# Last attention of a four-layer kernel: two groups of four heads share 128 rows of context, with two output products and two spreads of the inverse sums

### Which function is being tuned?

```python
h = jnp.concatenate([x, latents], axis=1)                       # 512 keys
q = (latents @ q_w + q_b).reshape(b, k_len, NH, DH)
kv = (h @ kv_w + kv_b).reshape(b, p + k_len, NH, DH, 2)
kmat, v = (kv[..., 0], kv[..., 1])
attn = jnp.einsum('bkhd,bnhd->bhkn', q, kmat) / DH
attn = jnp.where(full_mask[:, None, None, :], attn, -jnp.inf)
attn = jax.nn.softmax(attn.astype(jnp.float32), axis=-1).astype(q.dtype)
attn_out = jnp.einsum('bhkn,bnhd->bkhd', attn, v).reshape(b, k_len, H)
attn_out = attn_out @ out_w + out_b + residual
out = rmsnorm(attn_out, postnorm_w)
out = jax.nn.gelu(out @ mlp_w1 + mlp_b1) @ mlp_w2 + mlp_b2
return out + residual
```

### Which lines change?

Head 2m keeps its values in the first 16 of the 32 rows of its tile, and head 2m + 1 in the last 16. The heads of the groups are renumbered (tile j of groups 2e and 2e + 1 holds heads 8e + 2j and 8e + 2j + 1), so that groups 0 and 1 accumulate into one set of 128 rows without padding, and groups 2 and 3 into a second. Inversion, widening, spread, normalisation and output product are done twice instead of four times, and the output weight is the plain one, not a padded one. The places of these steps in the order of TensorE and VectorE change with it.

```diff
@@ dve_values3
-                m = v.tensor_tensor(v3[:, TC * n + c, :, 0:HD], bank[:, c * E:(c + 1) * E].rearrange("p (h d) -> p h d", d=HD),
+                m = v.tensor_tensor(v3_quarters[:, TC * n + c, :, 0:4:3, :],
+                                    bank[:, c * E:(c + 1) * E].rearrange("p (m h d) -> p m h d", h=2, d=HD),
...
@@ pe_layer3
             def context(g, halves=(0, 1)):
+                half = g % 2
                 for kh in halves:
                     for p in range(2):
                         pe.wait_ge(*turned_out(f"{g}{p}{kh}"))
-                if g:
-                    pe.wait_ge(S("r_c"), g)
+                if g == 0:
+                    pe.wait_ge(*turns.emptied("k3c"))
+                if g == 1:
+                    pe.wait_ge(S("r_ri"), 1)
+                if g == 2:
+                    pe.wait_ge(S("r_c"), 1)
...
-                            m = pe.matmul(ps[HP * j:HP * (j + 1), 7, 0:P], v3[:, kc, HPG * g + j, :], pT3[g % 2][j // HALF][:, kc, j % HALF, :],
-                                          start=(kc == 0), stop=(kc == 3))
+                            m = pe.matmul(ps[HP * j:HP * (j + 1), 7, 0:P], v3[:, kc, head_of(g, j), :], pT3[g % 2][j // HALF][:, kc, j % HALF, :],
+                                          start=(half == 0 and kc == 0), stop=(half == 1 and kc == 3), skip_group_check=True)
...
             transposes("101")
-            pe.wait_ge(*turns.emptied("k3c"))
-            spread(0)
             transposes("110")
...
             transposes("111")
             context(0)
+            spread(0)
             transposes("200")
             transposes("201")
             scores(3)
             context(1)
-            spread(1)
             transposes("211")
             transposes("210")
...
             pe.matmul(bank[:, 0:E], ident[:, :], y, start=True, stop=False)
-            joined(0)
             transposes("301")
             transposes("300")
             context(2)
-            spread(2)
             transposes("310")
+            joined(0)
             transposes("311")
-            joined(1)
             context(3, (0,))
-            spread(3)
+            spread(1)
             context(3, (1,))
-            joined(2)
-            m = joined(3)
+            m = joined(1)
@@ act_layer3
-                    s.wait_ge(S("r_inv"), g - 1)
@@ dve_layer3
+            def inverted(e):
+                v.wait_ge(S("r_p"), HPG * (2 * e + 2))
+                v.reciprocal(inv3[e], sum3[e].rearrange("p j h -> p (j h)")).then_inc(S("r_inv"), 1)
+            def spread_out(e):
+                v.wait_ge(S("r_e_full"), e + 1)
+                v.tensor_copy(ri3[e], spread_bank3(e)).then_inc(S("r_ri"), 1)
+            def normed(e):
+                v.wait_ge(S("r_ri"), e + 1)
+                v.wait_ge(S("r_o_full"), 2 * e + 2)
+                v.tensor_tensor(ctx3[:, e, :], ps[:, 7, 0:P], ri3[e], ALU.mult).then_inc(S("r_c"), 1)
...
             key_out(bank, 0, 2).then_inc(S("r_k"), 1)
             turns.done(key_out(bank, 1, 3), "k3c")
-            inverted(0)
...
             largest(2, 1)
+            inverted(0)
             largest(2, 2)
...
             turned("200")
             spread_out(0)
+            largest(3, 0)
             normed(0)
-            inverted(1)
-            largest(3, 0)
             largest(3, 1)
             largest(3, 2)
             turned("211")
             largest(3, 3)
+            turned("300")
+            inverted(1)
+            turned("311")
             spread_out(1)
             normed(1)
-            inverted(2)
-            turned("300")
-            spread_out(2)
-            normed(2)
-            inverted(3)
-            turned("311")
-            spread_out(3)
-            normed(3)
```

More of the change, by code:

```diff
@@ L70 @@
     ('wq1', [P, EC * H2 * D2]), ('wo1', [P, H2 * E]), ('wq2', [P, EC * H2 * D2]), ('wo2', [P, H2 * E]),
-    ('fc1', [P, EC * F]), ('fc2', [P, FC * E]), ('l3_att', [P, 2 * EC * NH * HP + EC * E + NG * E]),
+    ('fc1', [P, EC * F]), ('fc2', [P, FC * E]), ('l3_att', [P, 2 * EC * NH * HP + 2 * EC * E]),
     ('l3_w1', [P, EC * F]), ('l3_w2', [P, FC * E])]
@@ L291, in build @@
         vw3 = cut(z_a, 10240, EC, E)
-        ow_pad = cut(z_a, 10752, NG, E)
+        ow = cut(z_a, 10752, EC, E)
         l3_w1 = cut(z_s, 0, EC, F)
@@ L299, in build @@
         pT3 = [[cut(zone, at + 1024 * n, 2 * TC, HPG // 2, P) for n in range(2)] for zone, at in ((kv_zone, 8704), (z_a, 4608))]
-        ctx3 = cut(kv_zone, 10752, NG, P)
-        ri3 = [cut(kv_zone, 11264 + 128 * n, P) for n in range(2)]
-        wide3 = [cut(kv_zone, 11520 + 128 * n, HPG, HP) for n in range(2)]
+        v3_quarters = cut(kv_zone, 2560, 2 * TC, NH // 2, 4, HD)
+        ctx3 = cut(kv_zone, 10752, EC, P)
+        ri3 = [cut(kv_zone, 11264 + 128 * e, P) for e in range(EC)]
+        wide3 = [cut(kv_zone, 11520 + 128 * e, 2 * HPG, HD) for e in range(EC)]
         own = cut(kv_zone, 11776, E)
@@ L309, in build @@
         nmx3 = [cut(kv_zone, 14080 + HPG * n, HPG) for n in range(2)]
-        sum3 = [cut(kv_zone, 14602 + HPG * n, HPG) for n in range(2)]
-        inv3 = [cut(kv_zone, 14610 + HPG * n, HPG) for n in range(2)]
+        sum3 = [cut(kv_zone, 14602 + 2 * HPG * e, HPG, 2) for e in range(EC)]
+        inv3 = [cut(kv_zone, 14618 + 2 * HPG * e, 2 * HPG) for e in range(EC)]
         squares = cut(kv_zone, 14088, E)
@@ L562, in sp_loads @@
             sp.wait_ge(S("l2_o_full"), 1)
-            sp.dma_start(z_a[:, 9216:11776], d['l3_att'][:, 1024:3584]).then_inc(S("l3_in"), 16)
+            sp.dma_start(z_a[:, 9216:11264], d['l3_att'][:, 1024:3072]).then_inc(S("l3_in"), 16)
             load(sp, l3_w1, 'l3_w1', "mlp3_in")
@@ L1970, in dve_values3 @@
             for c in range(TC):
-                m = v.tensor_tensor(v3[:, TC * n + c, :, 0:HD], bank[:, c * E:(c + 1) * E].rearrange("p (h d) -> p h d", d=HD),
-                                    row('v3_b').rearrange("p (h d) -> p h d", d=HD), ALU.add)
+                m = v.tensor_tensor(v3_quarters[:, TC * n + c, :, 0:4:3, :],
+                                    bank[:, c * E:(c + 1) * E].rearrange("p (m h d) -> p m h d", h=2, d=HD),
+                                    row('v3_b').rearrange("p (m h d) -> p m h d", h=2, d=HD), ALU.add)
             return m.then_inc(S("r_v"), 1) if n == 0 else m
@@ L2001, in turn_ready, with spread_bank3 @@
                 eng.wait_ge(S("r_o_full"), int(t[0]) - 1)
-        def spread_bank(g):
-            return ps[:, 7, P:2 * P] if g + 1 < NG else ps[:, 1, 0:P]
+        def spread_bank3(e):
+            return ps[:, 1, 0:P] if e else ps[:, 7, P:2 * P]
         def score_bank(g, j):
@@ L2063, in context, with spread, joined @@
                         for j in range(HPG):
-                            m = pe.matmul(ps[HP * j:HP * (j + 1), 7, 0:P], v3[:, kc, HPG * g + j, :], pT3[g % 2][j // HALF][:, kc, j % HALF, :],
-                                          start=(kc == 0), stop=(kc == 3))
+                            m = pe.matmul(ps[HP * j:HP * (j + 1), 7, 0:P], v3[:, kc, head_of(g, j), :], pT3[g % 2][j // HALF][:, kc, j % HALF, :],
+                                          start=(half == 0 and kc == 0), stop=(half == 1 and kc == 3), skip_group_check=True)
                 if halves[-1] == 1:
                     m.then_inc(S("r_o_full"), 1)
[L2069 to L2080, removed]
+            def spread(e):
+                pe.wait_ge(S("r_wide"), e + 1)
+                pe.matmul(spread_bank3(e), wide3[e].rearrange("p n d -> p (n d)"), ident[:, :], start=(e == 1), stop=True,
+                          is_transpose=True, skip_group_check=True).then_inc(S("r_e_full"), 1)
+            def joined(e):
+                pe.wait_ge(S("r_c"), e + 1)
+                return pe.matmul(bank[:, 0:E], ctx3[:, e, :], ow[:, e, :], start=False, stop=(e == EC - 1))
             query_part(0, 0)
@@ L2184, in exps @@
                     s.wait_ge(S("r_tr_full"), max(TURNS3.index(f"{g - 2}{j // HALF}{kh}") for kh in range(2)) + 1)
-                    s.wait_ge(S("r_inv"), g - 1)
                 s.activation(sc3[g % 2][:, j, :], ps[:, score_bank(g, j), :], ACT.Exp, bias=nmx3[g % 2][:, j:j + 1],
-                             accum_out=sum3[g % 2][:, j:j + 1]).then_inc(S("r_p"), 1)
+                             accum_out=sum3[g // 2][:, j, g % 2:g % 2 + 1]).then_inc(S("r_p"), 1)
             def turned(t):
@@ L2325, in pool_layer3 @@
         def pool_layer3(g):
[L2326 to L2331, removed]
+            for e in range(EC):
+                g.wait_ge(S("r_inv"), e + 1)
+                g.tensor_copy(wide3[e], wide(inv3[e], 2, [P, 2 * HPG, HD])).then_inc(S("r_wide"), 1)
             g.wait_ge(S("y_sq"), 1)
@@ L2374, in chunks, with tiled_heads @@
     return np.ascontiguousarray(w.reshape(k, P, -1).transpose(1, 0, 2).reshape(P, -1))
+def tiled_heads():
+    return [2 * HPG * (g // 2) + 2 * j + g % 2 for g in range(NG) for j in range(HPG)]
 def pad_heads(w):
```

(8 more changed lines are left out.)

### What did one profiled run look like?

The page is one execution under the profiler, slowest core; times in us unless marked ns, Lnnn a source line. Parts: engine busy times, 40 slices in busy tenths (PEclk is TensorE's granted clock), DMA queues, the critical chain, the costliest instruction groups (busy, mean ns, idle before and its releaser), DMA issues.

```text
span 369.5 us, 6854 instructions; the slowest of 8 cores (368.9 to 369.5 us)
## 1 busy us (share of the span) xinstructions
PE 362.3 (98%) x2454; PEld 307.3 (83%) x2454; DVE 205.4 (56%) x539; ACT 196.7 (53%) x479; POOL 148.8 (40%) x178
## 2 busy tenths in 40 slices
PE   8999999999999999999999999999999999999997
PEld 6588889988868887889789999878999998887776
DVE  4589655479826886302345656534665654028930
ACT  3256234368933798251656655442756662527832
POOL 2235223654322652342347756552658745000010
PEclk9999999999999999999999999999999999999999
DMA  7998825612310500049993000074000000000000
GB/s 194 287 294 264 251 85 141 192 42 57 87 59 0 141 4 2 2 135 271 332 316 142 0 4 0 2 237 135 0 3 1 2 0 2 0 2 0 4 2 14
DMA packets 9381, 34.21 MB, mean 93 GB/s; under 512 B 1058, under 2 KB 2180, under 8 KB 7428
## 3 DMA queue, kind: packets, MB, share of 16 engines
q1 hardware_dynamic: 9348, 33.77, 31.2%
HBM read 33.64 MB, written 0.13 MB: 91 GB/s over the span
## 4 chain that ended last, share of the span: by engine, by line
PE 84%; DVE 11%; issue 2%; ACT 1%; DMA 1%; POOL 0%; DVEq 0%; ACTq 0%; POOLq 0%
PE ps L1650 8%; PE ps L1630 7%; PE ps L403 7%; PE ps L1661 6%; PE ps L653 5%; PE ps L1611 5%; PE ps L1641 4%; PE ps L380 3%; PE ps L630 3%; DVE z_a L1414 3%; DVE z_a L1009 3%; PE ps L1186 2%; PE ps L2051 2%; PE ps L1238 2%; PE ps L1200 2%
## 5 line engine op out<-in xcount | busy, mean ns | idle before, releaser
L1848 POOL TENSOR_TENSOR z_a<-z_a,z_w 128x512 f32<-128x512 f32 x32 | 33.1, 1039 | 45.6 <-DVE z_w L1782 45.6
L1716 ACT ACTIVATE z_a<-ps,z_w 128x257 f32<-128x257 f32 x64 | 30.0, 473 | 18.8 <-DVE z_w L1774 18.8
L1725 ACT ACTIVATE z_a<-ps 128x512 f32<-128x512 f32 x32 | 19.2, 599 | 30.0 <-PE ps L1641 30.0
L1630 PE MATMUL ps<-kv_zone,z_w 128*128 128x257 f32 x128 | 33.2, 382 | 0.2
L609 POOL TENSOR_TENSOR w_lo<-z_s,w_hi 128x512 fp32r<-128x512 f32 x22 | 28.1, 1279 | 13.0 <-ACT w_hi L604 5.4
L1650 PE MATMUL ps<-z_a,kv_zone 128*128 128x256 f32 x128 | 33.0, 380 | 0.0
L1792 DVE TENSOR_SCALAR w_hi<-ps,cols 128x256 fp32r<-128x256 f32 x32 | 15.5, 484 | 27.5 <-PE ps L1650 27.5
L1774 DVE TENSOR_REDUCE z_w<-ps 128x2 f32<-128x514 f32 x32 | 22.2, 693 | 13.5 <-PE ps L1630 13.5
L1323 ACT ACTIVATE z_a<-z_a 128x256 f32<-128x256 f32 x64 | 27.9, 502 | 0.7 <-DVE z_a L1414 0.5
L1630 PEld LDWEIGHTS ps<-kv_zone,z_w 128*128 128x128 f32 x128 | 22.0, 190 | 2.8 <-DVE z_w L1765 1.0
L1405 DVE SCALAR_TENSOR_TENSOR ps<-ps,z_a 128x512 f32<-128x512 f32 x32 | 21.1, 694 | 5.2 <-PE ps L1186 5.2
(11 more groups left out here) (278 smaller groups left out, 922.1 us busy)
## 6 DMA issues: line engine op xcount, KB each, us to landing
z_s<-wkv_dram SPq DMA_DIRECT2D x32, 256.0 KB, 3.8
z_w<-w_dram SPq DMA_DIRECT2D x2, 1024.0 KB, 7.3
z_s<-wq_dram SPq DMA_DIRECT2D x1, 2048.0 KB, 9.1
z_a<-wo_dram SPq DMA_DIRECT2D x1, 2048.0 KB, 17.7
z_a<-wq_dram SPq DMA_DIRECT2D x1, 2048.0 KB, 13.6
z_w<-wo_dram SPq DMA_DIRECT2D x1, 2048.0 KB, 19.6
z_a<-fc_dram SPq DMA_DIRECT2D x2, 1024.0 KB, 23.4
z_s<-l_w_dram SPq DMA_DIRECT2D x2, 1024.0 KB, 12.1
```

Source lines behind the costliest of these rows:

```text
L1630: m = pe.matmul(ps[:, 2 * (h % 2) + q, 0:KEYS], qT[(h // 2) % 2][:, h % 2, q * P:(q + 1) * P], kT[a][:, h, :], start=True, stop=True)
L1716: m = s.activation(pr[h % 2][:, q, :], ps[:, 2 * (h % 2) + q, 0:KEYS], ACT.Exp, bias=small["neg"][h % 2][:, q:q + 1], accum_out=small["sum ...
L1848: g.tensor_tensor(part, part, wide(small["inv"][h % 2], 2, [P, TC, T]), ALU.mult).then_inc(S("l2_norm"), 1)
```

### How long did it take before?

| | |
|---|---|
| time of the runs | 371.47 us, median of 3 (371.41 to 371.85) |
| span of the profiled execution, slowest core (core 3) | 369.5 us |
| spans of the eight cores | 368.9 to 369.5 us |
| granted TensorE clock, mean | 0.999 to 1.000 on every core |
| TensorE busy | 362.3 us, 98% of the span |
| VectorE, ScalarE, GpSimd busy | 205.4, 196.7, 148.8 us |
| chain that ended last | TensorE 84%, VectorE 11%, issue 2%, ScalarE 1%, DMA 1% |

### What happened to the run time?

About level: a run takes 0.15% more time than it did.

The changed kernel takes 372.14 us (median of 19 runs) against 371.52 us for the kernel before in the same series. The ratio is 1.0015, 95% interval 1.0008 to 1.0021: slower by 0.3 to 0.8 us, although TensorE has less to do. The forecast was 371.95 us. The ratio and its interval go by the fast runs alone: in 1 of the 19 runs, and in 3 of the 19 of the kernel before, some cores had a lower granted clock.

A forecast was written before the change was run, and what follows sets the result against it. TensorE was taken to bound the stretch from 335 us to the end. VectorE's late copy costs 0.8 us, 0.3 is recovered: 0.5 us slower, about 371.95 us, range 371.1 to 372.6.

The forecast's parts named there:

- TensorE bounds the stretch: From 335 us to the end: two spreads and two output products removed from TensorE would alone gain 0.95 us, giving 370.5.
- VectorE waits until 348.45: Between group 3's first two "largest": VectorE waits for group 1's context, normalises, resumes at 348.75, 0.85 us later than before.
- TensorE arrives about 0.7 us early: Ahead of the turns of 301 and 300: TensorE, with less work, arrives about 0.7 us early and waits.
- The turns of 301 follow 0.8 us later: Turns of 301 and 300, without slack, slip 0.8 us behind the copy of 211; net 0.5 us slower.
- the third spread: Behind the late turns of 301 and 300, only this TensorE spread is recovered, 0.26 us.
- The way to the other side: Earlier normalisation or slack in exponentials and copies absorbs the wait: 370.6 us; chance of faster by over 0.2%: 0.13.

### Why was the prediction right?

**The main cause.** The kernel became 0.6 us slower because the first normalisation, which now needs the context of two groups, was placed between the first and second "largest" of the last group ("largest" is VectorE's search for the largest score of a head). VectorE waited 0.39 us there for the context product and worked 0.29 us. So its copy of piece 211 (probabilities of group 2, turned by TensorE) ended 0.78 us later, the last 0.1 us of it from the spread of the inverse sums that now stands ahead of the turns of group 2. TensorE may turn piece 301, of the last group, into the same bank only after that copy. With only that normalisation moved behind the fourth "largest", the kernel took 371.54 us instead of 372.14, as fast as before (0.9998, interval 0.9988 to 1.0008). With it one "largest" later, so that the wait vanished and the operation stayed, it took 371.65 us.

**TensorE bounds the stretch; by its work alone the gain is 0.95 us, 370.5 us.** This was the sum that the prediction set up and then did not believe. It was not to be had even with VectorE's order mended, since that kernel was level with the one before. Two of the pieces counted there (a spread and a product) stood ahead of a turn that waited for the copy of 211: TensorE's first weight load for it came 0.12 us after the end of that copy both before (349.73 to 349.85) and after (350.51 to 350.63). A second product stood where TensorE would otherwise have waited for the copy of piece 310. The kernel before with three of its four products left out took 371.56 us, against 371.53 with them, with TensorE busy 8.80 instead of 10.00 us in the ten microseconds concerned. The row that looked full was full partly because work happened to lie in its waits. Nor did the sum take off the spread that was put ahead of the context of group 1, for which the prediction itself allowed 0.15 us; it measured 0.10 us. A kernel with both the normalisation and the first product moved was not run.

The Trainium skill says on this, in "Perfetto Trace Analysis", section "Identifying the Most-Contended Engine", that the busy share of matmuls is a poor measure of TensorE's headroom, and that the achieved share of its peak arithmetic and the busy share of weight loads are to be used. The trace agrees on the matmul row: in the same ten microseconds before the change it is full, 10.00 us, and the weight loads take 7.36. Neither number says where the slack lies; the waits and the traces of the experiments did.

**VectorE waits until 348.45, goes on at 348.75, and the copy of 211 ends near 350.6.** It normalised from 348.43, went on at 348.63, and the copy ended at 350.51. The times came from adding rows of before in each engine's written order, and hit within 0.12 us.

**TensorE arrives about 0.7 us early and waits.** It was 0.43 us early: its work ahead of these turns ended at 349.75 instead of 350.18, by the product alone. The spread taken out ahead of the turns of 211 shows as nearly nothing, as the matmul that adds the residual, behind those turns, began at 349.15 instead of 349.16. The wait was 0.91 us.

**The turns of 301 follow 0.8 us later; only the third spread, 0.26 us, is recovered; sum 0.5 us.** The sum came near the measured 0.6 us, and both terms were off in opposite directions, so its closeness is partly luck. These are the rows of before on which that rests (start us, us, engine, line, operation):

```profile
349.85 0.97 PEld L2051 LDWEIGHTS ps<-ident,kv_zone 128*128 128x128 f32 x8
...
350.03 1.04 PE L2051 MATMUL ps<-ident,kv_zone 128*128 128x128 f32 x8
...
352.18 1.04 PE L2051 MATMUL ps<-ident,kv_zone 128*128 128x128 f32 x8
...
353.25 0.69 DVE L2253 COPY z_a<-ps 128x512 f32<-128x512 f32 x1 [0.17 <-PE ps L2051]
...
353.58 0.65 PE L2064 MATMUL ps<-z_a,kv_zone 128*32 128x128 f32 x16
...
354.41 0.65 PE L2064 MATMUL ps<-z_a,kv_zone 128*32 128x128 f32 x16
```

The turns of 301 began 0.63 us later (350.66 instead of 350.03), as before the change they had started 0.30 us behind the copy's end and now started 0.15 us behind it. The recovery was smaller: the lag fell to 0.48 us at the turn of 310 (352.66 instead of 352.18), when the spread ahead of it was gone, and then rose to 0.54 at the first half of the last context (354.12 instead of 353.58) and 0.66 at its second half (355.07 instead of 354.41). The last rise was overlooked. The first output product now stands between the turns of 310 and 311 instead of behind both, so that piece 311 is turned later and its copy ends at 354.92 instead of 353.94, and the second half of the context needs that copy. With the product back ahead of the turn of 301 the kernel took 372.03 us, 0.11 less. So the forecast of 0.5 us was 0.1 us low: the late copy cost 0.63 us and not 0.8, and the recovery of 0.26 us came to nothing on balance.

**The way to the other side,** slack in the copies and exponentials that keeps most of the 0.95 us, did not come: ahead of the turn of 301 there was 0.15 us of it. The exponential of the second head of group 3 began at 349.35 instead of 348.65, in step with the "largest" that feeds it.

**Not the cause.** That two groups accumulate in one set of 128 rows costs nothing that shows: the context product takes 1.08 us before and after. The values written to alternating halves take 0.75 us for two pieces, before 0.76.

### What carries over to other kernels?

Work taken from the engine that looks full pays only if nothing else sets the start of what stands behind it. List each instruction behind the removed one with the copy, exponential or normalisation that it needs, and when that ends. When two small steps are merged into one, the merged step waits for the later input: on an in-order engine put it behind the work that does not need that input. Here one line of order was worth 0.6 us, and the two spreads, two normalisations and two products saved were worth nothing that could be measured once that line was mended.

The Trainium skill states in "PSUM — Partial Sum Buffer", section "Engine vs sequencer instructions", that the queue of VectorE is strictly first in, first out. The trace agrees: the second "largest" had its scores since 347.35, when the first began, and ran only at 348.63, behind the normalisation.

### What did the runs show of the hardware?

The same released wait did not always cost the same. From the end of ScalarE's copy of piece 310 to the first matmul that needs it went 0.17 us before (353.41 to 353.58) and 0.16 us after (353.96 to 354.12), with TensorE at work until then. In the kernel before without three of its output products, their waits kept, TensorE was idle there and it was 0.25 us (353.22 to 353.47). An idle TensorE alone does not explain it: in the changed kernel with the first product moved ahead of the turn of 301 it had been idle for 0.34 us and began 0.14 us after the copy (353.89 to 354.03). That kernel has no wait for a normalisation behind the one for the copy; the slower one has it, and so has the kernel before, which met it with TensorE at work. At the last output product it is alike: 0.15 us from the end of the normalisation where a kept wait stands ahead (355.38 to 355.53), 0.05 us in the changed kernel (356.13 to 356.18), TensorE idle in both. So the wait instructions around an idle start are the likelier reason, but no run changed them alone.

These starts do not hide a gain from leaving out the products. The copy of piece 310, which ends ahead of both, ended at the same time as before (353.22 + 0.19 = 353.41), so up to there nothing had been gained.
